# Moving two shared down tiles behind the routed experts, and the order of splits in the third norm stage

**Profile.** One profiled execution on the slowest core, in us unless ns is written; L12 is line 12 of the kernel. 1 busy time (PEld: TensorE's weight loads), 2 busy tenths in 40 slices (PEclk: granted clock), 3 DMA queues, 4 the chain that ended last, 5 costly groups with the idle time before them and its releaser, 6 DMA issues.

```text
span 921.6 us, 17057 instructions
## 1 busy us (share of the span) xinstructions
PE 892.5 (97%) x7280; PEld 734.7 (80%) x7280; DVE 529.1 (57%) x827; ACT 349.3 (38%) x510; POOL 152.2 (17%) x146
## 2 busy tenths in 40 slices
PE   5999999999999999999999999999999999999995
PEld 5878787878787878788999888887788787788654
DVE  6665455454554546785344344798666467777225
ACT  5633333433323333665253211444542535543210
POOL 0022313122213131210000000013003311223110
PEclk9999999999999999999999999999999999999998
DMA  9001010101020103049900100700402669999847
GB/s 346 13 32 36 1 36 1 35 1 36 1 81 2 35 2 115 2 98 272 304 3 1 47 1 0 280 2 1 162 27 81 217 247 369 358 361 322 303 149 263
DMA packets 30764, 106.93 MB, mean 116 GB/s; under 512 B 3522, under 2 KB 4546, under 8 KB 26978
## 3 DMA queue, kind: packets, MB, share of 16 engines
q1 hardware_dynamic: 25154, 87.46, 27.6%
q0 software_dynamic: 4672, 16.82, 5.7%
q10 hardware_dynamic: 864, 1.57, 0.5%
HBM read 87.18 MB, written 18.66 MB: 115 GB/s over the span
## 4 chain that ended last, share of the span: by engine, by line
PE 85%; DVE 7%; ACT 3%; DMA 2%; issue 2%; POOL 0%; SPq 0%; ACTq 0%; POOLq 0%; DVEq 0%
PE ps L646 20%; PE ps L647 19%; PE ps L648 19%; PE ps L1114 6%; PE ps L709 4%; PE ps L1100 3%; PE ps L724 2%; PE ps L923 2%; PE ps L925 2%; PE ps L924 2%; DMA token_rows<-arena,to_row 1%; DVE arena L1845 1%; PE ps L757 1%; PE ps L695 1%; PE ps L1076 1%
## 5 line engine op out<-in xcount | busy, mean ns | idle before, releaser
L646 PE MATMUL ps<-arena_r 128*125 128x512 f32 (+2 forms) x544 | 206.1, 379 | 3.1 <-DVE arena_r L1526 3.1
L647 PE MATMUL ps<-arena_r 128*125 128x512 f32 (+2 forms) x544 | 198.2, 364 | 0.0
L648 PE MATMUL ps<-arena_r 128*125 128x512 f32 (+2 forms) x544 | 198.0, 364 | 0.0
L646 PE MATMUL ps<-hT,arena_r 128*128 128x448 f32 (+1 forms) x368 | 136.5, 371 | 2.6 <-DVE hT L1571 1.3
L648 PE MATMUL ps<-hT,arena_r 128*128 128x448 f32 (+1 forms) x368 | 134.4, 365 | 0.0
L647 PE MATMUL ps<-hT,arena_r 128*128 128x448 f32 (+1 forms) x368 | 134.4, 365 | 0.0
L646 PEld LDWEIGHTS ps<-arena_r 128*125 128x125 f32 (+1 forms) x544 | 102.1, 188 | 20.6 <-issue 3.9
L648 PEld LDWEIGHTS ps<-arena_r 128*125 128x125 f32 (+1 forms) x544 | 101.9, 187 | 13.7
L647 PEld LDWEIGHTS ps<-arena_r 128*125 128x125 f32 (+1 forms) x544 | 102.1, 188 | 10.7
L1188 ACT ACTIVATE arena<-arena,mbias,mscale 125x448 f32<-125x448 f32 x96 | 66.1, 752 | 105.2 <-DVE arena L1653 105.2
L646 PEld LDWEIGHTS ps<-hT,arena_r 128*128 128x128 f32 (+1 forms) x368 | 68.3, 186 | 11.5 <-issue 2.3
(11 more groups left out here) (254 smaller groups left out, 1360.0 us busy)
## 6 DMA issues: line engine op xcount, KB each, us to landing
land_e<-in_e SPq DMA_DIRECT2D x16, 1408.0 KB, 8.5
arena<-in_e SPq DMA_DIRECT2D x21, 512.0 KB, 8.0
sorted_rows<-arena POOLq DMA_DIRECT2D x1, 7453.0 KB, 60.1
arena<-in_e SPq DMA_DIRECT2D x5, 1408.0 KB, 6.4
land_c<-in_ctx SPq DMA_DIRECT2D x8, 752.0 KB, 4.2
arena<-sorted_rows SPq DMA_DIRECT2D x21, 257.0 KB, 10.0
land_w<-in_gu SPq DMA_DIRECT2D x8, 512.0 KB, 17.8
arena<-in_e SPq DMA_DIRECT2D x21, 192.0 KB, 9.9
```

The source lines that it names most:

```text
L646: mm(into, a[0], w[0], start=begins and i == 0, stop=False)
L647: mm(into, a[0], w[1], start=False, stop=False)
L648: last = mm(into, a[1], w[0], start=False, stop=ends and i == len(operands) - 1)
```

**Timings so far.**

| what | value |
|---|---|
| median of 3 runs | 922.56 us (921.39 to 935.64) |
| the profiled execution: its own time, its span | 923.33 us, 921.6 us |
| TensorE, VectorE, ScalarE, GpSimd busy, share of the span | 97%, 57%, 38%, 17% |
| granted TensorE clock, mean | 0.996 |
| TensorE busy in 725 to 739, 739 to 760, 760 to 840 us | 13.19 of 14, 21.00 of 21, 80.00 of 80 us |
| TensorE busy in 895 to 912, 912 to 921 us | 16.40 of 17, 0.03 of 9 us |
| share of the DMA engines busy in the same five stretches | 0.74, 0.70, 1.03, 0.55, 0.88 |
| shares of the chain that ended last | PE 85%, DVE 7%, ACT 3%, DMA 2%, issue 2% |
| expert weights, e13 (1408 KB) and e2 (512 KB), median from issue to landing, 720 to 840 us | 8.5 us, 8.4 us |

**Reference program.**

```python
x = x + tanh(g_xattn[1]) * _L1_xattn_ref(_layernorm(x), ctx_2048, ...)
x = x + tanh(g_ffn[1]) * _L1_ffn_ref(_layernorm(x), gate_w, w1, w2, w3, sw1, sw2, sw3)

def _L1_ffn_ref(x, gate_w, w1, w2, w3, sw1, sw2, sw3):
    def _swiglu(t, wa, wb, wo):
        h = silu(t @ wa.T) * (t @ wb.T)
        return h @ wo.T
    t = x.reshape(-1, 512)                      # 896 tokens
    weights, indices = top_k(softmax(t @ gate_w.T), 2)
    for e in range(16):                         # w1, w3: 352 x 512, w2: 512 x 352
        w_e = sum(where(indices == e, weights, 0.0), axis=-1)
        y = y + _swiglu(t, w1[e], w3[e], w2[e]) * w_e[:, None]
    z = _swiglu(t, sw1, sw3, sw2)               # shared: 704 hidden columns
    return y + z
```

**Modification.** Of the shared down products, tiles 0 and 1 now run ahead of the first expert (the chunks of tile 1 partly between its first rows), two chunks of tile 2 between the first and second expert, one ahead of the last down product, and the rest of tile 2 and tiles 3 to 6 behind it. Banks, the copies of the shared weights that outlive their slot (`sh2_kept`, `h4_kept`), and the order of SyncE's loads follow: sorted rows 0 and 1 are loaded ahead of the weights of expert 2, and the weights of expert 3 wait for the later copies. At the end VectorE adds the read-back rows first and the shared product last for tiles 4 to 6. In the third norm stage tile 3's low half is made ahead of tile 4's norm, tile 4's transposes move between the first two gate and up products, and the second chunk of shared weights is split ahead of tiles 5 and 6.

```diff
--- before.py
+++ after.py
@@ -51,7 +51,7 @@
 ROWS_MAX = 29
 EXTRA_MIN = 3
 ROW = D + 2
-BEFORE = 4
+BEFORE = 2
 LN_EPS = 1e-5
 Z_EPS = 1e-6
 P_EPS = 1e-8
@@ -234,7 +234,7 @@
         land_h = [land_s] * 4 + [landing(f"land_h{m}", A_HL[m], TOK) for m in (4, 5)]
         hsh = [halves(31744 + m * TOK, A_HL[m], land_h[m], TOK) for m in range(6)]
         sh2_kept = at_r(896, 6, D)
-        h4_kept = at_r(3968, TOK - BEFORE * P)
+        h4_kept = at_r(A_Q, TOK - BEFORE * P)
         silu1 = [at(45824 + i * TOK, 2, HALF) for i in range(2)]
 
         A_E = A_KV - 16
@@ -447,7 +447,7 @@
             return k1_last if b == B - 1 else k1
 
         KEY_BANK = (6, 5, 4, 6)
-        SHARED_BANK = (4, 5, 0, 1, 0, 1, 2)
+        SHARED_BANK = (7, 1, 2, 0, 1, 4, 5)
 
         def summed(n):
 
@@ -538,27 +538,26 @@
             load_up(1)
             load_down(0)
             load_down(1)
+            sp.wait_ge(ff_h, MC + 5)
             sp.wait_ge(ff_mm, MC + 6)
+            sp.wait_ge(scattered, 16 * 2 * NT)
             sp.wait_ge(up_ld[0], 16)
-            load_up(2)
+            load_rows(0)
+            sp.wait_ge(up_ld[1], 16)
+            load_rows(1)
             sp.wait_ge(dn_ld[0], 32)
             load_down(2)
-            sp.wait_ge(ff_h, MC + 6)
-            sp.wait_ge(scattered, 16 * 2 * NT)
-            sp.wait_ge(up_ld[1], 16)
             sp.wait_ge(up_ld[0], 32)
-            load_rows(0)
-            load_rows(1)
+            load_up(2)
+            sp.wait_ge(up_ld[1], 32)
+            load_rows(3)
             sp.wait_ge(up_ld[0], 48)
             load_rows(2)
-            sp.wait_ge(up_ld[1], 32)
-            load_rows(3)
             sp.wait_ge(h_high, MC + 8)
-            sp.wait_ge(y_mm, 3 * NT + BEFORE - 1)
+            sp.wait_ge(h_high, MC + 9)
+            sp.wait_ge(y_mm, 3 * NT + BEFORE)
             sp.wait_ge(up_ld[1], 48)
             load_up(3)
-            sp.wait_ge(h_high, MC + 9)
-            sp.wait_ge(y_mm, 3 * NT + BEFORE)
             sp.wait_ge(dn_ld[1], 32)
             load_down(3)
             for e in range(NSLOT, NE):
@@ -627,7 +626,10 @@
                     first = P + j * TOK + t * P
                     sp.dma_start(back[t][j], y_dram[first:first + P, :]).then_inc(back_ld[t][j], 16)
             for t in range(0, NT, 2):
-                sp.wait_ge(out_st, 1 + t)
+                if t < BEFORE + 2:
+                    sp.wait_ge(out_st, 1 + t)
+                else:
+                    sp.wait_ge(y_sv, 3 * NT + t + 1)
                 sp.dma_start(out_t[t], x[:, t, :]).then_inc(x_ld, 16)
             sp.wait_ge(x_ld, 16 * (NT + 1))
 
@@ -837,7 +839,7 @@
                     if t < 2:
                         pe.wait_ge(y_sv, n - 1)
                     to_tokens(n, product_of)
-                    if t >= 2:
+                    if 2 <= t < NT - 1 or t == NT - 1 and stage < 2:
                         ln_transposes((stage + 1) * NT + t - 2)
 
             def output_of_0(t, into):
@@ -1003,6 +1005,7 @@
             pe.wait_ge(g1_sv, 8)
             pe.wait_ge(gu_low, MC + 1)
             gate_up(0, sh13[0], P, 0, 0)
+            ln_transposes(4 * NT - 3)
             gate_up(0, sh13[0], P, 0, 1)
             last_transposes(3)
             pe.wait_ge(y_sv, 3 * NT)
@@ -1045,8 +1048,12 @@
             pe.wait_ge(w_low, nth("sh2"))
 
             def shared_part(t, first, end):
-                if first == 0 and 2 <= t < NT - 1:
-                    pe.wait_ge(y_sv, 3 * NT + t - 1)
+                if first == 0 and t == 1:
+                    pe.wait_ge(ff_silu, MC + 6)
+                if first == 0 and t == 2:
+                    pe.wait_ge(ff_h, MC + 6)
+                if first == 0 and t == 4:
+                    pe.wait_ge(y_sv, 3 * NT + 2)
                 into = ps[:, SHARED_BANK[t], :]
                 for m in range(first, end):
                     z = SH_CHUNKS[m]
@@ -1054,9 +1061,9 @@
                         pe.wait_ge(h_low, MC + m + 1)
                     h, w = ([half[0:z, t * P:(t + 1) * P] for half in hsh[m][:2]],
                             [half[0:z, m, :] for half in sh2[:2]])
-                    if t >= BEFORE - 1:
+                    if t >= BEFORE:
                         w[0] = sh2_kept[0:z, m, :]
-                        if t >= BEFORE and m == 4:
+                        if m == 4:
                             h[1] = h4_kept[0:z, (t - BEFORE) * P:(t - BEFORE + 1) * P]
                     mm(into, h[0], w[0], start=m == 0, stop=False)
                     mm(into, h[0], w[1], start=False, stop=False)
@@ -1064,14 +1071,15 @@
                 if end == 6:
                     last.then_inc(y_mm, 1)
 
-            for t in range(BEFORE - 1):
-                shared_part(t, 0, 6)
+            shared_part(0, 0, 5)
+            shared_part(1, 0, 1)
+            shared_part(0, 5, 6)
 
             pe.wait_ge(tables_set, 1)
             last3, last2, last1, tiles = counts(pe)
 
             def rows_first(e):
-                pe.wait_ge(up_ld[e % 2], (48, 32, 64, 48)[e] if e < NSLOT else 32 * (e // 2 + 1))
+                pe.wait_ge(up_ld[e % 2], (32, 32, 64, 48)[e] if e < NSLOT else 32 * (e // 2 + 1))
                 for k in range(KC):
                     last = nc.tensor.transpose(ps[:, 6, k * P:(k + 1) * P], xr[e % NSLOT][:, k * P:(k + 1) * P], ident[:])
                 last.then_inc(xg_tr, 1)
@@ -1121,12 +1129,13 @@
                     last = nc.tensor.transpose(ps[:, 7, c * P:(c + 1) * P], hmoe[:, c * P:(c + 1) * P], ident[:])
                 last.then_inc(hx_tr, 1)
 
+            shared_part(1, 1, 3)
             rows_first(0)
-            pe.wait_ge(h_high, MC + 8)
-            shared_part(BEFORE - 1, 0, 3)
+            shared_part(1, 3, 6)
             up_first(0)
             rows_first(1)
-            shared_part(BEFORE - 1, 3, 6)
+            pe.wait_ge(h_high, MC + 7)
+            shared_part(2, 0, 2)
             hidden_T(0)
             for n in range(1, NE):
                 up_first(n)
@@ -1149,9 +1158,9 @@
             down_expert(last2)
             hidden_T(last1)
             pe.wait_ge(h_high, MC + 9)
-            shared_part(BEFORE, 0, 1)
+            shared_part(BEFORE, 2, 3)
             down_expert(last1)
-            shared_part(BEFORE, 1, 6)
+            shared_part(BEFORE, 3, 6)
             for t in range(BEFORE + 1, NT):
                 shared_part(t, 0, 6)
 
@@ -1411,11 +1420,13 @@
                 gated_high(i)
             act.wait_ge(filled, 16)
             for t in range(NT):
+                if t == 5:
+                    ln_save(3 * NT + t - 2)
                 ln(3 * NT + t)
-                if t >= 2:
+                if t >= 2 and t != 5:
                     ln_save(3 * NT + t - 2)
-                if t in (3, 4):
-                    feed_high(MC + t - 3, sh13[t - 3], sh13_ld[t - 3])
+                if t in (3, 5):
+                    feed_high(MC + t // 5, sh13[t // 5], sh13_ld[t // 5])
             ln_save(4 * NT - 2)
             ln_save(4 * NT - 1)
             act.wait_ge(sh_ld, 32)
@@ -1442,7 +1453,7 @@
 
             def expert_high(e):
 
-                act.wait_ge(up_ld[e % 2], (16, 16, 32, 64)[e] if e < NSLOT else 32 * (e // 2 + 1))
+                act.wait_ge(up_ld[e % 2], (16, 16, 48, 64)[e] if e < NSLOT else 32 * (e // 2 + 1))
                 if e >= 2:
                     act.wait_ge(gu_mm, e - 1)
                 elif e == 1:
@@ -1475,15 +1486,16 @@
                 act.wait_ge(xg_tr, n + 1)
                 fn(xgT_r[0], ps[:, 6, :].rearrange("p (k t) -> p k t", k=KC), ACT.Copy).then_inc(xg_sv, 1)
 
+            rows_high(0)
             expert_high(1)
             fn(sh2_kept[:, 0:4], sh2[0][:, 0:4].bitcast(F32), ACT.Copy).then_inc(h_high, 1)
-            fn(sh2_kept[0:96, 4:6], sh2[0][0:96, 4:6].bitcast(F32), ACT.Copy).then_inc(h_high, 1)
-            act.wait_ge(h_low, MC + 5)
-            fn(h4_kept[0:96], hsh[4][1][0:96, BEFORE * P:TOK].bitcast(F32), ACT.Copy).then_inc(h_high, 1)
-            rows_high(0)
             for n in range(NE - 1):
                 silu_tile(n)
                 rows_high(n + 1)
+                if n == 0:
+                    fn(sh2_kept[0:96, 4:6], sh2[0][0:96, 4:6].bitcast(F32), ACT.Copy).then_inc(h_high, 1)
+                    act.wait_ge(h_low, MC + 5)
+                    fn(h4_kept[0:96], hsh[4][1][0:96, BEFORE * P:TOK].bitcast(F32), ACT.Copy).then_inc(h_high, 1)
                 if n + 2 < NE:
                     expert_high(n + 2)
             act.sem_inc(xs_rdy, NE)
@@ -1501,7 +1513,10 @@
                 first = P + TOK + t * P
                 act.dma_start(back[t][1], y_dram[first:first + P, :]).then_inc(back_ld[t][1], 16)
             for t in range(1, NT, 2):
-                act.wait_ge(out_st, 1 + t)
+                if t < BEFORE + 2:
+                    act.wait_ge(out_st, 1 + t)
+                else:
+                    act.wait_ge(y_sv, 3 * NT + t + 1)
                 act.dma_start(out_t[t], x[:, t, :]).then_inc(x_ld, 16)
 
 
```

(36 more changed lines are left out.)

**Effect.** New time over old: 0.9974, so close to no change.

The changed kernel takes 921.23 us (median of 20 runs) against 924.02 us for the kernel before in the same comparison; the ratio is 0.9974 with a 95% interval of 0.9964 to 0.9984. The change is 2.8 us faster (924.02 - 921.23), where 7.0 us were forecast (922.6 - 915.6).

What follows compares the result with a forecast made beforehand. The prediction took TensorE, busy for 97% of the span, to bound the kernel. It summed 922.6 - 6.9 (moved products) + 1.4 (tail) - 2.2 (norm stage) + 0.7 (new waits) = 915.6 us, range 912.5 to 919.8.

Steps and rivals of the forecast that it cites:

- the norm stage: Third norm stage: two TensorE waits of 1.1 us close and one of 0.8 us shrinks, counted as 2.2 us together.
- the moved products: Thirty shared down products, 0.23 us apart, no longer stand ahead of the experts' end, which should come 6.9 us earlier.
- The expert stretch: First expert rows to last down product: TensorE almost without a gap, so work that only changes places there costs the same.
- the tail: End of the kernel: TensorE's last product ends where the additions ended, then one addition and the store follow; 1.4 us added.
- a slack of about 5 us per expert in the weight loads: Expert weight loads: about 5 us to spare per expert, though the queues are full from 760 us on.
- new small waits: At the last transposes and the first experts: new waits of TensorE costing 0.7 us.
- a third wait: Norm stage, ahead of the last hidden chunk: the wait of 0.8 us shrinks, within the 2.2 us counted together.
- The first transposition of sorted rows: Start of the experts: expected near 732 us for 738.8 before, without a long gap, as sorted rows can be ready near 730.
- The way to a slower kernel: First four experts wait about 3 us each for weights or splits; with the longer tail about 926 us; slower by over 2%: 0.01.

**Why the prediction was wrong.**

The change was forecast to make the kernel 7.0 us faster and made it 2.8 us faster. The main cause: the stream of expert loads was full, and it moved only part of the way with TensorE. The forecast said that moving shared products behind the experts lets the experts begin and end 6.9 us earlier. They began earlier and did not end so much earlier: TensorE reached the first expert down product 7.6 us earlier in the profiled execution and the last only 4.2 us earlier, since the same expert work took 150.8 us for 147.4.

Of the 7.6 us, 1.0 us was scatter ahead of every edit, 2.8 us came from the norm stage and 3.8 us from the moved products; the forecast had 8.4 us for the two together (6.9 + 2.2 - 0.7). The expert stretch, which the forecast left as long as it was, gave back 3.4 us and the tail 1.6 us. That makes 1.6 us faster (6.6 - 3.4 - 1.6), or 2.6 us with the scatter; the medians of 20 runs differ by 2.8 us.

The loads explain the 3.4 us. Between 750 and 840 us the DMA engines moved 365 GB/s before and 371 GB/s after; what changed is that an expert's gate and up weights landed 11.7 us after their issue for 8.6, and its rows 14.1 us for 11.1. From 755 to 840 us the engine that issues the loads, SyncE, waited 52.9 us for TensorE to free slots before the change and not at all after it; there it waited 62.2 us for earlier loads to land. The loop of extra tiles then issued its second gate and up load only 4.9 us earlier (842.9 for 847.8), and TensorE, which had come 7.6 us earlier, waited 2.6 us for these tiles' rows. The Trainium skill ("DMA: Bandwidth & Descriptors", section "Bandwidth") names about 358 GB/s, half of a stack's 716 GB/s, as what binds a core's transfers between HBM and SBUF. The 365 to 371 GB/s here lie 2 to 4% above it, so the figure is no hard bound for this kernel, and that the stream was full is read from the waits and the times to landing.

The proof is in runs with fewer bytes. With the down weights of experts 5 to 16 cut from 704 to 96 KB and everything else as in the changed kernel, the expert stretch took 147.5 us and the kernel 917.31 us for 921.23; the slowest of its 5 runs, 918.18 us, was faster than the fastest of the 20 of the changed kernel, 919.39 us. With small down loads on both sides (the extra tiles too) the change was worth 5.6 us, with full ones 2.8 us. The same cut in the kernel before brought no difference that can be told (923.48 us for 924.56, ratio 0.9989, 0.9976 to 1.0003), so it is not the bytes by themselves that cost time but an earlier TensorE that meets them.

Point by point:

- The step that failed: the forecast took TensorE for the only bound of the expert stretch, so that taking work away ahead of it would shift the whole stretch by 6.9 us, and put the stretch's change in length at nothing. It read this from a TensorE busy for 80.00 of 80 us; beside it stood a share of the DMA engines of 1.03. Two resources were full together, and the forecast trusted a slack of about 5 us per expert in the weight loads. Some 3 us of such a slack went, as the loads land 3 us later after their issue. In the 16 experts this cost TensorE nothing (80.00 of 80 us busy after the change too). The loss came in the loop of extra tiles, where the loads had been 2.9 us ahead of TensorE at the first tile and 0.4 at the fourth; after the change they were 0.2 us ahead at the first and behind from then on. The stretch grew by 3.4 us, of which 2.6 us are TensorE's waits for rows; for the other 0.8 us the list of waits names no cause.
- The lead of the moved products at the start was mis-sized as well. Thirty products at 0.23 us are right as a count, but from the first shared down product to the first expert down product the stretch shrank from 27.1 to 23.3 us, 3.8 us for 6.9. The forecast had 0.7 us for new small waits. The new order puts the reading of tile counts into registers behind three products that had just waited for VectorE, and TensorE then stood still for 1.9 us; all five kernels with the moved products show this pause (1.8 to 1.9 us), the three without them do not. In three of the five (the changed kernel and both with small expert loads) the granted clock was the lower level for the next matmuls, and there the start took 23.1 to 23.3 us; in the other two it took 21.6 and 21.7 us, so the slower clock cost about 1.6 us. That the register reads are what fills the pause follows from their place in the program; no run took them away.
- The new order of splits in the norm stage was forecast at 2.2 us, for two waits of TensorE of 1.1 us each; a third wait, of 0.8 us ahead of the last hidden chunk, was named and added nothing to the sum. Alone the norm stage measured 3.3 us (ratio 0.9959, 0.9941 to 0.9976), and the interval just holds 2.2; both waits of 1.1 us went and the third stayed at 0.8. In the full change the stretch from the first addition to the first shared product shrank from 85.6 to 82.8 us. That it keeps its gain fits with its moving routing, rows and loads along with TensorE: its row loads took 10.7 us to land, 11.1 before. But its profiled execution does not show this cleanly: its expert stretch took 148.4 us, 1.0 us more, and its tail 2.0 us less than in the kernel before, and neither is explained. It is the whole gain of the change; the moved products alone took 925.12 us against 924.56, ratio 1.0007 (0.9990 to 1.0024).
- The tail was forecast 1.4 us longer and came 1.6 us longer in the profiled executions (from the last down product to the end 23.5 us for 21.9). The closeness is partly luck: two other kernels with the old tail took 19.9 and 20.0 us for it, and the other four with the new one 22.5 to 22.9.
- The first transposition of sorted rows was forecast near 732 us and came at 731.4. The way to a slower kernel that the prediction named, late weights for experts 2 and 3, did not come about: the waits for landed tiles stand in the extra tiles at the end, not in the first four experts.

Other explanations fell. Taking the scatter of result rows out of the loop left the time at 921.41 us and the expert stretch at 150.6 us, so the chain of result rows is not the main cause. Nor are the loop's serial loads by themselves: with the down weights of experts 5 to 16 cut and the loop's own in full, TensorE waited for no rows. They have a part in it: in the kernel before they are issued at least 8.8 us apart, for TensorE's 8.1 us per tile, and so use up a lead.

What stays open: how much of the 1.9 us pause and of the slower clock behind it would reach the end; the loads could swallow a part of what is won there, as they did with the rest. Open too is whether the rate of the DMA engines or SyncE's own order sets the pace of the full stream, since SyncE lets a load go only when those of two experts earlier have landed. Smaller loads ease both, and no run loosened these waits.

**What to carry to other kernels.**

Where TensorE shows no idle time, look at the DMA share of the same stretch before you bring TensorE's work forward: if it is about 1, as here, the lead can turn into longer times to landing (8.6 us became 11.7). Then look at what the engine that issues the loads waits for: as long as it waits for TensorE, the loads can still follow; once it waits for earlier loads, they cannot. Here the change that moved the source of the loads with the products (the norm stage ahead of the routing) kept its gain, and the one that only took TensorE's work out of the way did not. A quick test is to cut the bytes in both kernels: if the change is then worth clearly more (here 5.6 us for 2.8), the stream holds it back.

**What the runs showed of the hardware that was not expected.**

- Nearly the same rate with very different times to landing: at 365 to 371 GB/s over 90 us the 1408 KB load took 8.6 us or 11.7 us, and at 297 GB/s, with small down loads, 6.5 us. Here the time to landing told the two kernels with full loads apart, and the rate hardly did.
- A pause of 1.9 us in TensorE after steady work was followed in the changed kernel by matmuls 0.43 us apart for 0.23. The stretches 721 to 726.8, 728.7 to 731.3 and 732.5 to 740 us (PE, PEld, DVE, ACT and POOL busy, PEclk, DMA share, GB/s) show the granted clock ahead of it, behind it and a little later:

```profile
721.00:726.80 5.80, 5.69 (x24) 3.99 (x22) 3.02 (x3) 4.01 (x4) 0.00 (x0) 1.00 0.55 157
728.70:731.30 2.60, 2.59 (x6) 1.97 (x7) 0.41 (x1) 0.00 (x0) 0.00 (x0) 0.52 0.91 348
732.50:740.00 7.50, 7.50 (x43) 6.86 (x42) 5.58 (x8) 6.46 (x7) 0.19 (x1) 1.00 0.24 70
```

  0.52 is close to the lower of the two levels, 1.2 GHz for 2.4. The same pause left the clock at 1.00 in the kernel with the moved products alone and in the one without the scatter of result rows in the loop. The Trainium skill ("TensorE: Matmul & The Clock Gate", section "What's actually happening") has the gate pass either half or all of the clock pulses, depending on how busy the array has been; the two levels seen here agree.
